# Graph attention with layer norm: idle products removed, second-half gathers two ahead, x loaded behind B, H's first part in pairs

## The diff under test

Four things: the idle products behind blocks 11 to 15 are gone; the fetch of block b of the second half waits for the low part of block b-2 instead of b-6 (and the gathers of XW are put four blocks ahead of their block, where before each stood right behind the fetch of its block); x is loaded after the five loads of B instead of before them; the first part of H waits for B in eight pairs of blocks instead of in groups of 2, 2, 4, 4, 4.

```diff
-AHEAD = 6
-IDLE_FROM = 11
+AHEAD = 2
...
-            sp.wait_ge(S["bt_added"], NB * NC)
-            sp.dma_start(xs.rearrange("p (b f) -> p b f", b=NB), x.rearrange("(b p) f -> p b f", p=P)).then_inc(S["x_in"], 16)
-
             sp.wait_ge(S["b_zero"], 16 * (NB - MOVED))
             sp.wait_ge(S["num_ready"], LAST)
             sp.wait_ge(S["b_out"], 16 * MOVED)
             for g, (b, n) in enumerate(BACK):
                 sp.dma_start(B16[:, b:b + n, :, :].rearrange("p b d f -> p b (d f)"),
                              d_b.rearrange("(b p) f -> p b f", p=P)[:, b:b + n, :]).then_inc(S[f"b_in{g}"], 16)
+            sp.wait_ge(S["bt_added"], NB * NC)
+            sp.dma_start(xs.rearrange("p (b f) -> p b f", b=NB), x.rearrange("(b p) f -> p b f", p=P)).then_inc(S["x_in"], 16)
...
-            for b in range(NB):
-                if b == NB - 1:
-                    pool.wait_ge(S["slots_ready"], 1)
-                if b >= AHEAD:
-                    wait_lo(pool, NB + b - AHEAD)
-                fetch(NB + b)
+            def fetch_xw(b):
+
                 nc.gpsimd.indirect_dma_start(
                     out=xws[:, b * FEAT:(b + 1) * FEAT], out_offset=None, in_=d_xw,
                     in_offset=bass.IndirectOffsetOnAxis(ap=perm[:, 1, 2, b:b + 1], axis=0)).then_inc(S[f"xws_in{b // XG}"], 16)
+
+            for b in range(AHEAD):
+                fetch(NB + b)
+            for b in range(XG):
+                fetch_xw(b)
+            for b in range(AHEAD, NB):
+                if b == NB - 1:
+                    pool.wait_ge(S["slots_ready"], 1)
+                wait_lo(pool, NB + b - AHEAD)
+                fetch(NB + b)
+                if b + XG - AHEAD < NB:
+                    fetch_xw(b + XG - AHEAD)
...
             for n in range(NB):
                 add_sums(n)
-                if n >= IDLE_FROM:
-                    for _ in range(4):
-                        nc.tensor.matmul(num[0], E[:, 0, :], A[:, 0, 0, 0, 0:W], start=True, stop=True)
...
             for b0, n in PARTS:
-                for k0, kn in (BACK if b0 == PARTS[0][0] else ((0, NB),)):
+                for k0, kn in ([(k, 2) for k in range(0, NB, 2)] if b0 == PARTS[0][0] else ((0, NB),)):
                     if b0 == PARTS[0][0]:
                         pe.wait_ge(S["b_added"], k0 + kn)
```

## What the kernel has to compute

```python
XW = x @ W
s_col, s_row = XW @ a[0, :f], XW @ a[0, f:]
den = exp(leaky_relu(s_row[:, None] + s_col[None, :], 0.01))
num = adj @ den
att = where(num != 0, den / num, 0)
out = layernorm(x + adj @ (att @ XW))
```

## The kernel as it stood

| | |
|---|---|
| time, median of 3 runs | 298.99 us (298.58 to 299.33) |
| profiled execution | 299.08 us, span 297.2 us |
| busy: TensorE, VectorE, ScalarE, GpSimd | 92%, 77%, 66%, 29% |
| granted TensorE clock, 50 us to 265 us | 1.00 in nearly every slice |
| idle products (L536) | 20, starting between 65.9 and 73.4 us |
| 84 to 147 us | TensorE busy 62.98 of 63.00, VectorE 59.06, ScalarE 54.97 |
| column sums of blocks 5 and 6 of the second half (L516, L518) | start at 107.4 and about 107.8 us |
| load of x (L273) | issued at 240.0, landed 5.8 us later |
| loads of B (L279) | 5, issued between 246.5 and 248.9, landed 2.1 to 4.0 us later |

### One profiled run, no edit

The page is one execution under the profiler, slowest core; times in us unless marked ns, Lnnn a source line. Parts: engine busy times, 40 slices in busy tenths (PEclk is TensorE's granted clock), DMA queues, the critical chain, the costliest instruction groups (busy, mean ns, idle before and its releaser), DMA issues.

```text
span 297.2 us, 5687 instructions
## 1 busy us (share of the span) xinstructions
PE 272.5 (92%) x1944; PEld 162.8 (55%) x1944; DVE 228.8 (77%) x359; ACT 195.6 (66%) x264; POOL 87.1 (29%) x97
## 2 busy tenths in 40 slices
PE   8794679989999999999998999999999788999995
PEld 3593428334454555554553445444444347999994
DVE  0798697999999999998949688899788844633174
ACT  2499466898899898896789797978688640000001
POOL 6502387777233676200000000077301050000000
PEclk9855556999999999999999999999999999999998
DMA  6000698996242454400000000001100055010111
GB/s 169 7 2 2 169 335 288 340 341 199 79 154 86 127 164 130 141 0 2 0 2 0 0 2 0 0 29 45 35 1 2 0 156 164 2 35 2 37 35 38
DMA packets 13975, 24.70 MB, mean 83 GB/s; under 512 B 1792, under 2 KB 8320, under 8 KB 13952
## 3 DMA queue, kind: packets, MB, share of 16 engines
q0 software_dynamic: 5632, 18.88, 19.0%
q1 hardware_dynamic: 8320, 5.50, 6.4%
HBM read 21.23 MB, written 3.15 MB: 82 GB/s over the span
## 4 chain that ended last, share of the span: by engine, by line
PE 68%; DVE 11%; issue 5%; DMA 2%; ACT 2%; POOL 1%; POOLq 0%; SPq 0%; DVEq 0%
PE ps L567 25%; PE ps L659 9%; PE ps L598 8%; PE ps L592 5%; PE ps L661 4%; DVE A L222 4%; PE ps L561 2%; PE ps L578 2%; PE ps L396 2%; PE ps L490 2%; PE ps L536 1%; PE ps L516 1%; PE ps L457 1%; PE ps L518 1%; DMA D<-d_b 1%
## 5 line engine op out<-in xcount | busy, mean ns | idle before, releaser
L567 PE MATMUL ps<-A,D 128*128 x372 | 85.9, 379 | 0.4
L567 PEld LDWEIGHTS ps<-A,D 128*128 x372 | 36.0, 97 | 40.4 <-issue 7.7
L1159 DVE SCALAR_TENSOR_TENSOR stage<-ps,stage 128x1024 f32<-128x1024 f32 (+1 forms) x33 | 39.2, 1188 | 10.7 <-ACT stage L832 10.6
L337 POOL DMA_INDIRECT A<-adjT,perm x31 | 35.5, 1145 | 34.1 <-DVE A L222 20.3
L820 ACT ACTIVATE stage<-ps 128x1024 f32<-128x1024 f32 (+1 forms) x33 | 32.8, 993 | 19.0 <-PE ps L578 19.0
L357 POOL DMA_INDIRECT d_b<-crow,ranku x16 | 18.0, 1124 | 85.9 <-DVE crow L1177 72.9
L1163 DVE SCALAR_TENSOR_TENSOR stage<-rrow,cfloor,stage 128x1024 f32<-128x1024 f32 (+1 forms) x33 | 41.3, 1252 | 1.3
L659 PE MATMUL ps<-D,A 128*128 128x256 f16 x240 | 39.8, 273 | 1.1 <-DVE D L1198 1.1
L661 PE MATMUL ps<-D,A 128*128 128x128 f16 x240 | 39.7, 219 | 0.0
L222 DVE SCALAR_TENSOR_TENSOR A<-A,ecol 128x1024 f16<-128x1024 f32 x31 | 39.1, 1294 | 0.5
L598 PE MATMUL ps<-stage,xws 128*128 128x512 f32 x76 | 36.9, 608 | 1.8 <-DVE stage L1163 1.8
(11 more groups left out here) (240 smaller groups left out, 438.7 us busy)
## 6 DMA issues: line engine op xcount, KB each, us to landing
tmp<-xT SPq DMA_DIRECT2D x4, 256.0 KB, 4.3
d_xw<-stage SPq DMA_DIRECT2D x1, 1024.0 KB, 5.1
D<-d_b SPq DMA_DIRECT2D x3, 256.0 KB, 3.3
out<-crow SPq DMA_DIRECT2D x2, 256.0 KB, 2.3
A<-adjT,perm POOLq DMA_INDIRECT x31, 5.5
out<-crow SPq DMA_DIRECT2D x3, 128.0 KB, 2.0
xws<-d_xw,perm POOLq DMA_INDIRECT x16, 3.7
d_b<-crow,ranku POOLq DMA_INDIRECT x16, 2.5
```

The costliest lines, as they stand in the source:

```text
L337: nc.gpsimd.indirect_dma_start(out=raw[n], out_offset=None, in_=rows, in_offset=bass.IndirectOffsetOnAxis(ap=perm[:, 0, h, b:b + 1], axis= ...
L567: nc.tensor.matmul(num[bank + c], D[:, d, bass.ds(slot, 1), :], A[:, h, bass.ds(k, 1), a, c * W:(c + 1) * W], start=False, stop=False, ski ...
L1159: V.scalar_tensor_tensor(L, num_of(t), 1.0 / 256, L, ALU.mult, ALU.mult).then_inc(S["num_read"], 1)
```

## Expected

TensorE was taken to bound the loop and the stage of H, with VectorE's order of work deciding where the change acts; -0.3 + 0.3 - 0.2 - 0.65 = -0.85 us, with some give in the head 298.0 us, range 296.9 to 299.3.

## Timing with the edit

Slower: a run takes 0.76% more time than it did.

The changed kernel takes 302.05 us (median of 9; 300.36 to 302.33; two more executions took 300.98 and 303.69) beside 299.44 us for the kernel before in the same comparison: 1.0076 times as long, 95% interval 1.0055 to 1.0097, by this ratio some 2.3 us slower. The forecast was 298.0 us, within 296.9 to 299.3.

The account below looks back on a forecast made before the run.

Parts of the forecast that it names:

- The idle products come off for 0.3 us, and the clock does not fall.: Ahead of loop step 1: taking out the idle products saves about 0.3 us, with the granted clock expected not to fall.
- The products delay step 0 by 0.7 us, and step 1 waits for the low part of D.: Loop head: idle products delay step 0 about 0.7 us, but step 1 also waits for D's low part, ending at 78.33.
- The late gathers cost 0.3 us.: Loop, blocks 6, 9 and 12: gathers 0.7 us late, TensorE slack over 1 us at 9 and 12; cost 0.3 us.
- x out of the way gives 0.2 us.: Loads of B: without x's megabyte in the way the last scatter may land 0.2 us sooner.
- Pairs give 0.65 us.: First part of H: after VectorE's last addition TensorE works off two blocks instead of four, saving 0.65 us.
- The rival: Loop: late gathers of blocks 6, 9, 12 make TensorE wait, 2.5 us in all less gains, 300.4 us; chance of slower 0.11.

## Looking back

### Why the prediction was wrong

The main cause of the slower kernel is TensorE's clock. (Each block is kept as an fp16 copy, the cast, and a low part, what the copy leaves over, which VectorE makes; D, the exact tiles, has such a low part too. TensorE adds up the 16 blocks of the first half, then runs a loop of 33 steps that begins with step 0, and at the end makes H in parts from B.) With the idle products gone TensorE stands for 2.64 us between the sums of block 14 and block 15 of the first half; the granted clock falls from 1.00 (2.4 GHz) to 0.50 (1.2 GHz) for 6.8 us, step 0 of the loop takes 2.74 us for the products that took 1.47, and step 1 starts 10.30 us behind VectorE's last low part instead of 8.45. All of the loop hangs behind step 1. In the runs, the changed kernel with the products put back took 1.0030 times the time of before instead of 1.0076, and its granted clock over the whole span rose from 0.931 to 0.942 in the mean of all executions; the kernel before with the products alone taken out took 1.0141. The second cause is the gathers two blocks ahead: alone they make the kernel 1.0063 times as long, and the changed kernel with the old gathers took 1.0050 instead of 1.0076.

- **"The idle products come off for 0.3 us, and the clock does not fall."** This is the step that failed. It took as its evidence that TensorE had gaps of 0.2 to 0.7 us between earlier blocks at full clock. But between blocks 14 and 15 VectorE puts a low part of D (1.2 us) and a cast (0.75 us) in front of the low part that TensorE waits for, so the gap there is 2.64 us, nearly four times the longest one that the argument had covered. The trace of before had all of it: the idle products behind block 14 kept TensorE working up to the sums of block 15 at 71.90 us, which wait for a low part that ends at 71.79. Taking the products out of that shows the gap. Instead of -0.3 the term was +1.85 us in the changed kernel's profile, and 2.2 and 3.1 us in two others without the products. With 8 products in this one gap and none elsewhere the clock stayed at 1.00 in the profile. The Trainium skill, "TensorE: Matmul & The Clock Gate", section "Part 1: The HAM clock gate", says that the clock has two states and that a monitor picks one by how busy TensorE has lately been. The trace agrees: 1.00 with the idle products in, TensorE busy for 18.62 of the 20.00 us from 62 to 82 us; without them 0.50 from 71.2 us on, a quarter of a microsecond ahead of the end of the standstill.
- **"The products delay step 0 by 0.7 us, and step 1 waits for the low part of D."** This was wrong as well, and hid the term's true size. Step 0 starts 3.98 to 4.02 us behind the last low part in all profiles, also at full clock with no idle product behind block 15 (3.98), as a wait for another low part of D stands in front of it in the program and ends 1.56 to 1.60 us ahead of step 0 in all eleven profiles. So the gain would have been next to nothing, not 0.3 us, had the clock stayed. And what stands ahead of step 1 is TensorE's own queue: ten more products that compute nothing, 2.16 us of them, which the change left behind step 0.
- **"The late gathers cost 0.3 us."** Right mechanism, wrong size. In the changed kernel VectorE does wait, for 0.69, 0.73 and 0.89 us, ahead of the casts of blocks 6, 9 and 12, as the sum of fetch and landing gave (0.7 us). The step that was wrong is the slack: it was counted to the column sums of those blocks, "over 1 us" for blocks 9 and 12. What TensorE waits for first behind block 9 is the low part of D for step 9, and that one is ready just when TensorE needs it in the kernel before (ends at 120.94, first product at 121.02). The loop grew by 1.13 us in the changed kernel, 1.08 of it by the start of step 9, and by 1.44 with the gathers alone. With a distance of three blocks all of it was gone (0.9996).
- **"x out of the way gives 0.2 us."** Not shown. The loads of B are issued sooner behind the last scatter (2.33 us instead of 2.66), but from the wait near 160 us to the last addition it is 95.19 us with x behind B and 95.08 before. x and pairs together gave 0.9985 (0.9971 to 0.9999), pairs alone 0.9973 (0.9949 to 0.9996). x was to land near 255 us, before the first part of H is read; it landed at 258.9 in the changed kernel, and VectorE's reading of that part waited 1.42 us for it. It cost nothing: the second part came 6.21 us behind the last addition, and 6.20 with x in front.
- **"Pairs give 0.65 us."** Right. From VectorE's last addition to the second part of H it takes 6.20 to 6.21 us with pairs and 6.86 to 6.87 without, in all profiles with full clock there.
- **The rival** (late gathers that make TensorE wait, 300.4 us) had the right direction and the smaller part of the cause; the fall of the clock had been dismissed and so had no price and no chance of its own.

What stays open: removing the idle products from the kernel before cost 4 us, of which its head shows 2.2. Its profile has B's last addition 1.3 us late and a second fall of the clock near 256 us, in the wait for B, worth 1.6 us (and its last low part came 0.6 us early). The Trainium skill, "TensorE: Matmul & The Clock Gate", section "HAM oscillation — how this bites in real kernels", tells of a kernel whose waits for DMA bring the clock down again each time; this one profile agrees (0.51 from 256 to 258 us). Why that wait brings it down in one kernel and not in others was not settled. Nor was what idle products do beside the clock: 8 behind block 14 left 1.0060, 8 and 4 behind blocks 14 and 15 left 1.0027, with full clock in both profiles, no execution whose mean clock shows a fall (0.937 to 0.948), and B's last addition 0.8 us late in both. A part of the 1.4 us that the products gave back in the changed kernel may be of this kind; in its profile it is not, as all of the 1.85 us lies between step 0 and step 1.

### What to carry to other kernels

Products that compute nothing are not waste until the row behind them has been checked: take them out on paper, read the longest standstill that is left, and give the fall of the clock a price (here six products at half speed, and the queue behind them) before counting the queue time saved. Check too that there is queue time to save: here the row behind waited for another engine anyway. When fetches are moved closer to their use, count the slack not only to the block's own readers but to everything that the waiting engine does next; the tightest of those, here a small subtraction that starts 4.7 us behind the delayed cast, sets the cost. And a wait in smaller groups in front of a chain of equal steps gives back exactly the part of the last group that no longer waits.

### What the runs showed of the hardware

- The clock fell to 0.50 at 71.2 us, near the end of a standstill of TensorE of 2.64 us (68.8 to 71.4), after 7 us in which it had been busy for 5.50, and it stayed there for 6.8 us although TensorE was busy for 5.8 us of the 6.6 us from 71.4 to 78 us.
- The fall does not come at a fixed place: in two other executions without the idle products it came at 71.7 us, half a microsecond after TensorE had taken up work behind a standstill of 2.30 us, and at 75.2 us, not in a standstill of 2.08 us but in one of 1.64 us behind it. The three cost 1.85, 2.2 and 3.1 us. With 8 idle products in the long gap a standstill of 1.61 us behind block 15 left the clock at 1.00.
- Four scatters of 64 KB took 3.6 to 4.0 us to land (median) beside the load of x in seven profiles, and 2.2 us without it in four; yet the end of VectorE's additions shows no gain from it: 95.12 to 95.46 us behind the wait near 160 us without, 95.08 to 96.35 with. The load of x itself took 5.8 to 6.3 us to land beside the scatters in these seven profiles and 7.1 to 7.7 us beside the loads of B in the four.
- The time from the start of the last low part to step 1 was 8.42 to 8.45 us in eight profiles at full clock, whatever idle products they had there.
